# Result fetches released by per-column tile counts, with a third of the additions on GpSimd

**Profile.** The page is one execution under the profiler, slowest core; times in us unless marked ns, Lnnn a source line. Parts: engine busy times, 40 slices in busy tenths (PEclk is TensorE's granted clock), DMA queues, the critical chain, the costliest instruction groups (busy, mean ns, idle before and its releaser), DMA issues.

```text
span 514.6 us, 7330 instructions
## 1 busy us (share of the span) xinstructions
PE 425.2 (83%) x1981; PEld 325.8 (63%) x1981; DVE 358.5 (70%) x582; ACT 228.7 (44%) x614; POOL 228.5 (44%) x221
## 2 busy tenths in 40 slices
PE   5699987876879998999998999996977579988800
PEld 4598877765856676767776777774654357656600
DVE  2547941278579997999999999998721045468952
ACT  3543233211446444565577766653643044644400
POOL 2610175566416775764000000047857624575662
PEclk9558788899799999999999999999988669999955
DMA  8999925456534565658733334355666545455473
GB/s 192 337 351 390 409 100 193 144 179 218 182 94 153 184 212 173 193 187 235 212 108 91 103 100 111 100 145 159 198 174 188 143 115 140 135 172 167 119 220 92
DMA packets 65957, 91.55 MB, mean 178 GB/s; under 512 B 8448, under 2 KB 57344, under 8 KB 65664
## 3 DMA queue, kind: packets, MB, share of 16 engines
q1 hardware_dynamic: 54144, 63.02, 40.0%
q0 software_dynamic: 9216, 25.96, 16.2%
q10 hardware_dynamic: 2560, 2.10, 1.6%
HBM read 43.48 MB, written 47.57 MB: 177 GB/s over the span
## 4 chain that ended last, share of the span: by engine, by line
PE 63%; DVE 11%; issue 10%; another core or an unknown queue 5%; ACT 4%; DMA 2%; SPq 2%; POOL 1%; DVEq 0%; POOLq 0%; ACTq 0%
PE gate L929 22%; PE ps_y L952 16%; PE ps_y L945 5%; PE up L919 4%; PE misc L824 3%; PE misc L795 3%; PE ps_y L884 2%; PE gate L862 2%; DVE sc L1027 1%; PE misc L979 1%; DVE prod L1027 1%; SPq L404 1%; PE up L862 1%; PE ps_y L824 1%
## 5 line engine op out<-in xcount | busy, mean ns | idle before, releaser
L929 PE MATMUL gate<-wrec,xgT 128*128 x444 | 155.7, 474 | 5.7 <-DVE inter_s L1438 2.7
L564 POOL DMA_INDIRECT xs_dram<-xrow,slot_i x96 | 106.1, 1105 | 70.4 <-DMA xs_dram<-xrow,slot_i 26.5
L952 PE MATMUL ps_y<-wrec,interT 88*128 x444 | 116.2, 385 | 0.1
L584 POOL DMA_INDIRECT gat<-y_dram,slot_i x50 | 56.1, 1121 | 131.5 <-DMA y_dram<-y_s 101.5
L929 PEld LDWEIGHTS gate<-wrec,xgT 128*128 128x128 f32 x444 | 77.9, 196 | 32.0 <-issue 9.2
L1438 DVE SCALAR_TENSOR_TENSOR inter_s<-gate,xg,gate_s 128x176 f32<-128x176 f32 x111 | 43.7, 394 | 71.8 <-ACT gate_s L689 38.3
L952 PEld LDWEIGHTS ps_y<-wrec,interT 88*128 88x128 f32 x444 | 76.4, 192 | 7.2 <-issue 0.6
L709 ACT ACTIVATE y_s<-ps_y 128x256 f32<-128x256 f32 x108 | 41.4, 383 | 59.5 <-PE ps_y L952 38.0
L689 ACT ACTIVATE gate_s<-gate 128x176 f32<-128x176 f32 x111 | 35.4, 319 | 67.6 <-PE gate L929 49.0
L945 PEld LDWEIGHTS ps_y<-ident,inter_s 128*88 128x88 f32 x222 | 25.9, 124 | 62.3 <-issue 38.7
L945 PE MATMUL ps_y<-ident,inter_s 128*88 128x128 f32 x222 | 43.3, 278 | 24.7 <-issue 9.9
(11 more groups left out here) (200 smaller groups left out, 669.4 us busy)
## 6 DMA issues: line engine op xcount, KB each, us to landing
xg<-xs_dram SPq DMA_DIRECT2D x111, 136.0 KB
y_dram<-y_s SPq DMA_DIRECT2D x111, 128.0 KB
xs_dram<-zrow SPq DMA_DIRECT2D x1, 9384.0 KB, 34.8
wrec<-wexp SPq DMA_DIRECT2D x14, 608.0 KB
xs_dram<-zrow SPq DMA_DIRECT2D x14, 408.0 KB
xn_dram<-xrow SPq DMA_DIRECT2D x8, 256.0 KB
qkv<-xn_dram SPq DMA_DIRECT2D x8, 256.0 KB
xs_dram<-xrow,slot_i POOLq DMA_INDIRECT x96
```

What stands on the lines that cost most here:

```text
L564: nc.gpsimd.indirect_dma_start(xs_dram[0:DONE[max(d for d in DONE if d <= c)] * P, :], bass.IndirectOffsetOnAxis(slot_i[:, o:o + 1], 0), x ...
L584: nc.gpsimd.indirect_dma_start(places[place_of(n)][:, there:there + H], None, y_dram[0:DONE[max(d for d in DONE if d <= first)] * P, :], b ...
L929: last = nc.tensor.matmul(guA[t % 2][:, 0:2 * I], xgT[:, t % 2, k * P:(k + 1) * P], wrec[:, bass.ds(record + k * 2 * I, 2 * I)], start=(k ...
L952: last = nc.tensor.matmul(ps_y[:, t % 2 * 2 * H:t % 2 * 2 * H + H], interT[:, t % 2, k * P:(k + 1) * P], wrec[0:HALF, bass.ds(record + KT ...
```

**Old kernel.**

| | before |
|---|---|
| time, median of 3 runs | 514.77 us (510.76 to 515.63) |
| profiled execution, its time | 516.37 us |
| profiled execution, its span | 514.6 us |
| TensorE busy | 425.2 us (83%) |
| VectorE busy | 358.5 us (70%) |
| ScalarE busy | 228.7 us (44%) |
| GpSimd busy | 228.5 us (44%) |
| chain that ended last, by engine | PE 63%, DVE 11%, issue 10%, another core or an unknown queue 5% |

**Reference program.**

```python
xn = _layernorm(x, axis=-1)
x = x + attn(xn, ...) + ffn(xn, ...)

# ffn, on hs = xn.reshape(2048, 256)
topk_idx, topk_weight = _gate(hs, gate_weight, bias)      # 6 of 16 experts
comb = zeros((T, E)).at[arange(T)[:, None], topk_idx].add(topk_weight)
for e in range(E):
    inter = silu(hs @ gate_proj[e].T) * (hs @ up_proj[e].T)
    out = out + comb[:, e:e + 1] * (inter @ down_proj[e].T)
y = out + (silu(hs @ shared_gate_w.T) * (hs @ shared_up_w.T)) @ shared_down_w.T
```

**Change tried.**

1. From the routing's slots a count of tiles is worked out for each of the 16 columns: VectorE copies each row's largest slot, TensorE transposes, VectorE takes the maximum over the 128 rows and shifts it right by 7, and TensorE transposes the 16 counts into one row (`needs`). GpSimd loads a count into a register for each column of a fetch group and waits for the number of results written, five more than the tile's index, which stands in for that tile having been stored. ScalarE runs four small instructions behind the loop that raise the same semaphore once the last four stores have landed.
2. GpSimd adds the first 12 fetches (columns 0 to 5) itself, each two fetches behind its issue. VectorE adds the other 30: 18 inside the loop from tile 83 on, 12 behind it. The order of the places changes with it.
3. Results are stored over the sorted rows in `xs_dram` (row pitch 272 numbers in place of 256), and `y_dram` is gone.

```diff
 GROUPS = ((0, 3), (3, 6), (6, 9), (9, 12), (12, 14), (14, 15), (15, 16))
+OWN = 2 * TOP
 FEW, PLACES = 4, 7
-for _n in range(24):
-    ADD_AT.setdefault(76 + 14 * _n // 9, []).append(_n)
+for _n in range(3 * TOP):
+    ADD_AT.setdefault(83 + 14 * _n // 9 if _n < 2 * TOP else 92 + _n, []).append(OWN + _n)
+NEEDS_AT = 34
 def place_of(n):
-    return n % FEW if n < 2 * FEW else n % PLACES
+    return n % FEW if n < OWN + FEW else (FEW + n - OWN - FEW) % PLACES
...
             engine.wait_ge(norm_ok, (c1 - 1) // TILES + 1)
-            engine.wait_ge(added, TOP * sum(first < c1 for first, _ in GROUPS))
+            if GROUPS[OWN // TOP][0] < c1:
+                engine.wait_ge(added, TOP * sum(first < c1 for first, _ in GROUPS[OWN // TOP:]))
...
-                sp.dma_start(y_dram[t * P:(t + 1) * P, :], y_s[:, t % YRING, :]).then_inc(put[t % YRING], 16)
+                sp.dma_start(xs_dram[t * P:(t + 1) * P, 0:H], y_s[:, t % YRING, :]).then_inc(put[t % YRING], 16)
...
-            def stored(c):
-                for i in range(YRING):
-                    pool.wait_ge(put[i], 16 * len(range(i, DONE[c], YRING)))
+            def stored(first, last):
+                for c in range(first, last):
+                    need = pool.value_load(needs[0:1, c:c + 1], min_val=YRING + 1, max_val=NT + YRING)
+                    pool.wait_ge(needs_ok, 1)
+                    pool.wait_ge(y_sb, need)
+            def add_own(n):
+                first, last, _ = FETCHES[n]
+                acc = yacc[:, first * H:last * H]
+                pool.wait_ge(got[place_of(n)], 16 * fetched(n))
+                if n:
+                    pool.wait_ge(own_added, n)
+                nc.gpsimd.tensor_tensor(acc, acc, places[place_of(n)][:, 0:(last - first) * H], ALU.add).then_inc(own_added, 1)
+            pool.wait_ge(y_ok, NBLK)
+            pool.wait_ge(needs_ok, 1)
             for n, (first, last, k) in enumerate(FETCHES):
-                if k == 0 and first in DONE:
-                    stored(first)
-                if before_at(n) is not None:
-                    pool.wait_ge(added, before_at(n) + 1)
-                elif n >= FEW:
-                    pool.wait_ge(att_ok, 2 * B)
+                if k == 0:
+                    stored(first, last)
+                before = before_at(n)
+                if before is None:
+                    if n >= FEW:
+                        pool.wait_ge(att_ok, 2 * B)
+                elif before < OWN:
+                    pool.wait_ge(own_added, before + 1)
+                else:
+                    pool.wait_ge(added, before - OWN + 1)
...
+                if 2 <= n < OWN + 2:
+                    add_own(n - 2)
...
+            for t in range(NT - YRING, NT):
+                act.wait_ge(put[t % YRING], 16 * (t // YRING + 1))
+                act.wait_ge(y_sb, t + YRING)
+                nc.scalar.activation(idle[:, :], lane_f[:, :], ACT.Copy).then_inc(y_sb, 1)
...
+            def column_needs():
+                dve.wait_ge(latest_ps, 1)
+                do(nc.vector.tensor_reduce(until, misc[0][0:TOK, 0:P], AX.X, ALU.max))
...
+                do(nc.vector.tensor_scalar(until_i[:, :], until_i[:, :], 7, None, ALU.logical_shift_right))
...
+                nc.vector.tensor_scalar(until, until_i[:, :], YRING + 1.0, None, ALU.add).then_inc(until_ok, 1)
...
+                    dve.wait_ge(own_added, OWN)
                     dve.wait_ge(added, sums.value())
                     nc.vector.tensor_tensor(acc, acc, part.rearrange("p t c -> p c t"), ALU.add).then_inc(norm_ok, 1)
...
             for i, _ in enumerate(late):
                 if i % 2:
-                    add_results(sums.value())
-            for n in range(sums.value(), len(FETCHES)):
+                    add_results(OWN + sums.value())
+            for n in range(OWN + sums.value(), len(FETCHES)):
                 add_results(n)
```

More of the change, by code:

```diff
@@ L208, in build @@
         xs_dram = nc.dram_tensor("xs_dram", [NT * P, XW], F32).ap()
-        y_dram = nc.dram_tensor("y_dram", [NT * P, H], F32).ap()
         yacc = at("yacc", [P, TOK * H])
@@ L225, in build @@
         slot_i = at("slot_i", [P, KEEP * TOK], I32)
+        until_i = at("until_i", [TOK, 1], I32)
+        needs = at("needs", [1, TOK], I32)
         w_row = at("w_row", [1, RT], I32)
@@ L304, in build @@
         got = [sem(f"got{i}") for i in range(PLACES)]
-        added = sem("added")
+        added, own_added = sem("added"), sem("own_added")
+        latest_ok, latest_ps, until_ok, until_ps, needs_ok = (
+            sem("latest_ok"), sem("latest_ps"), sem("until_ok"), sem("until_ps"), sem("needs_ok"))
         masks, zeros, gen, stat = sem("masks"), sem("zeros"), sem("gen"), sem("stat")
@@ L329, in build @@
         row = cst[:, C_ROW:CONSTS]
+        latest, until = rstd, mv[0:TOK, 0, 0:1]
         begins = sc[:, 0:5 * (PARTS + 1) * NE].rearrange("p (n e) -> p n e", n=5)
@@ L582, in _ @@
                 for c in range(first, last):
                     o, there = c * KEEP + k, (c - first) * H
-                    nc.gpsimd.indirect_dma_start(places[place_of(n)][:, there:there + H], None,
-                                                 y_dram[0:DONE[max(d for d in DONE if d <= first)] * P, :],
+                    nc.gpsimd.indirect_dma_start(places[place_of(n)][:, there:there + H], None, xs_dram,
                                                  bass.IndirectOffsetOnAxis(slot_i[:, o:o + 1], 0)).then_inc(got[place_of(n)], 16)
+                if 2 <= n < OWN + 2:
+                    add_own(n - 2)
@@ L954, in down_tile, with latest_slots, columns_needed @@
                 last.then_inc(yt_ps, 1)
+            def latest_slots():
+                pe.wait_ge(latest_ok, 1)
+                nc.tensor.transpose(misc[0][0:TOK, 0:P], latest[:, :], ident[:, :]).then_inc(latest_ps, 1)
+            def columns_needed():
+                pe.wait_ge(until_ok, 1)
+                nc.tensor.transpose(misc[0][0:1, P:P + TOK], until, ident[0:TOK, 0:TOK]).then_inc(until_ps, 1)
             def transpose_attention(j):
@@ L1006, in _ @@
                     columns(t + 2)
+                if t == NEEDS_AT - 2:
+                    latest_slots()
+                if t == NEEDS_AT + 6:
+                    columns_needed()
                 for j in TRANSPOSES_AT.get(t, ()):
+                    if j == 0:
+                        pe.wait_ge(needs_ok, 1)
                     transpose_attention(j)
@@ L1285, in routing @@
                 nc.vector.tensor_scalar(ediag[:, :], ident[:, :], one, None, ALU.mult).then_inc(ediag_ok, 1)
+                nc.vector.tensor_copy(latest[:, :], area(EIGHT, KEEP * TOK).rearrange("p (c k) -> p c k", k=KEEP)[:, :, 0]
+                                      ).then_inc(latest_ok, 1)
                 yield
@@ L1294, in tile_experts @@
                 nc.vector.tensor_scalar(e_row[:, :], misc[0][0:1, 384:384 + RT], float(H), None, ALU.add).then_inc(rows_ok, 1)
+            def column_needs():
+                dve.wait_ge(latest_ps, 1)
+                do(nc.vector.tensor_reduce(until, misc[0][0:TOK, 0:P], AX.X, ALU.max))
+                yield
+                settle()
+                do(nc.vector.tensor_scalar(until_i[:, :], until, -1.0, None, ALU.add))
+                yield
+                settle()
+                do(nc.vector.tensor_scalar(until_i[:, :], until_i[:, :], 7, None, ALU.logical_shift_right))
+                yield
+                settle()
+                nc.vector.tensor_scalar(until, until_i[:, :], YRING + 1.0, None, ALU.add).then_inc(until_ok, 1)
+                for _ in range(5):
+                    yield
+                dve.wait_ge(until_ps, 1)
+                nc.vector.tensor_copy(needs[:, :], misc[0][0:1, P:P + TOK]).then_inc(needs_ok, 1)
             def mult(u):
@@ L1550, in _ @@
             late = normalise()
+            counting = column_needs()
             sets = [[dve.alloc_register(f"weight_of{s}_{i}") for i in range(4)] for s in range(2)]
@@ L1566, in _ @@
                     next(heads)
+                if t >= NEEDS_AT:
+                    next(counting, None)
                 for j in PROJECTIONS_AT.get(t - 1, ()):
```

**Outcome.** New time over old: 1.0334, so slower.

| | before | after |
|---|---|---|
| time, median of 10 runs each, on one chip | 514.65 us (510.35 to 515.63) | 530.75 us (526.94 to 535.58) |
| ratio, with its 95% interval | | 1.0334 (1.0295 to 1.0373) |
| profiled execution, its time and span | 516.37 us, 514.6 us | 525.42 us, 523.7 us |
| VectorE busy, GpSimd busy | 358.5 us, 228.5 us | 355.8 us, 253.0 us |

What follows compares the result with a forecast made beforehand. The tile loop, bound by TensorE and VectorE, and the tail behind it set the end. Last addition at 496 us plus 6.1 us of stores gave 502, 12 us less; predicted 503 us, range 494 to 513.

Steps and rivals of the forecast that it cites:

- The step that failed: GpSimd's idle 101.5 us before its first fetch: with true counts it starts earlier and fits twelve additions of about 1.8 us.
- The tail: Behind the loop, 25.6 us of fetches and additions: twelve additions left instead of eighteen, last at 496 us, 12 us less.
- The way to the other side that was named: In the attention, GpSimd's additions hold VectorE up by 22 us, tail gives back 12: about 525 us; slower overall 0.10.
- The thin stretch: Loop at 385 to 418 us, TensorE busy 21.0 of 33 us: loss of about 12 us may shrink, stay or move.

**Why the prediction was wrong.**

The forecast was 503 us and faster; the kernel took 530.75 us and was 3.3% slower.

**The main cause.** VectorE's first additions of fetched rows stand in its program at tile 83, which it reaches at 372.5 us, and the rows for the first of them land at 388.7 us. The steps of the next tiles stand behind these additions, so this and three more late fetches, 28.5 us of waiting, stopped the loop. The six tiles concerned took 64.1 us instead of 41.9 in the kernel before, 22.2 us more. Counted by tiles, 12.5 us of that are of the late fetches. The other 9.7 us are of a hold of ScalarE and TensorE that goes with indirect DMAs issued without a pause and became longer.

Two runs bear this out. With VectorE's additions put at tiles 92 to 109 and nothing else altered, the waits vanish, the three tiles with the hold take 23.6 us instead of 38.2, and the kernel takes 502.5 us where the kernel before takes 520.15 us on the same chip, a ratio of 0.965 instead of 1.033. With the later fetches issued only after the one before had landed, the hold was gone and the four waits stayed, 27.9 us; the three tiles with the late fetches still took 23.2 us, close to the 25.9 us of all of the change. So the late fetches cost about as much with the hold as without it.

**The step that failed.** The prediction said that with true counts GpSimd "starts earlier and fits its twelve additions in there", in the 101.5 us that it idled, and it gave VectorE's additions in the loop no wait for their rows. It checked that there was room and not when the room ends. The first fetch moved only from 339.9 to 312.4 us. From there twelve fetches of three indirect DMAs, at least 1.25 us each (3.75 us a fetch), and the ten additions of about 1.9 us that stand between them took 71 us. VectorE was due at tile 83 about 60 us after that start, and the wait that was put at nothing was 28.5 us. But for the new start, these sizes could be read from the trace before. When GpSimd's additions were cut to a third of their numbers, the waits fell from 28.5 to 14.7 us and the ratio from 1.033 to 1.017, which shows that they make the fetches late.

**The tail: right in kind, too large in size.** The forecast was 12 us less behind the loop; the trace gives 17.3 us from the last result to the end instead of 26.0, 8.7 us less. The last addition was put 7 us behind the last result and came 11.9 us behind it, since the last column's fetches still wait for VectorE to free their places. The gain comes from VectorE having twelve additions left instead of eighteen, and not from the counts alone: with the counts but no additions on GpSimd the tail was 26.1 us, and the kernel took 527.03 us against 520.15 us before.

**The way to the other side that was named.** The prediction feared that GpSimd's additions would hold VectorE up in the attention by 22 us. Some of that is there: an attention step that takes 1.22 us before takes 2.7 us beside an addition of GpSimd. But from the store of tile 60's result to that of tile 82, where GpSimd's additions run beside the attention, the loop took 66.1 us instead of 64.9. So the kernel became slower in another way than the one feared, and that the 525 us of that way lie near the measured 530.75 us is chance.

**The thin stretch.** The prediction left open whether the loss at 385 to 418 us, where fetches are dense, would shrink, stay or move. It moved and grew: ScalarE was held at 406 to 438 us, while thirty indirect DMAs were issued without a pause instead of 21. With fetches issued only after the one before had landed, ScalarE's 33.5 us of such waits went to none, but the time rose to 549.23 us, because nearly every addition then waited for its fetch. So the hold hangs on dense fetches. The kernel before has it too, with 28.5 us for the three tiles concerned instead of 38.2; its growth is the smaller part of the loss.

**What is left open.** Which part of the chip holds ScalarE and TensorE while indirect DMAs come without a pause was not found. Nor is it known what else a hold needs: 27 indirect DMAs without a pause from 339.9 to 379.3 us in the kernel before came with none. And no run leaves the long hold as it was and takes only the late fetches away: with the additions later the hold is shorter too.

**What to carry to other kernels.**

When work moves to an idle engine, compare two clocks: when that engine will deliver (its start plus every piece of its queue, the moved work included) and when the consumer's program asks for it. Room in the sum of idle time says nothing about that. A consumer that also has the steps of the main loop in its program passes its wait on to the loop. Set the place of such waits anew whenever the producer's pace changes; here that one line turned 3.3% slower into 3.5% faster.

**What the runs showed of the hardware that was not expected.**

- An addition on GpSimd and a step of VectorE with two tensors as inputs lengthen each other by nearly the time that they overlap. An addition of 128x1024 in the attention takes VectorE 1.22 us, all 12 times before, and 2.71 or 2.72 us the four times after that it starts while GpSimd adds. GpSimd's own goes from 1.82 to 2.15 us:

```profile
350.44 2.15 POOL L595 TENSOR_TENSOR yacc<-yacc,gat 128x768 f32<-128x768 f32 x1
350.96 2.72 DVE L1497 TENSOR_TENSOR qkv<-qkv,prod 128x1024 f32<-128x1024 f32 x1
```

GpSimd's addition ends 1.63 us after VectorE's begins, and VectorE's takes 1.5 us longer than alone. Two shorter overlaps in the same trace fit: 0.77 us of overlap came with 0.64 us more (1.86 us), and 0.45 us with 0.31 us more (1.53 us). In the same way GpSimd's addition takes 0.33 us longer where a step of VectorE still has 0.48 us to run when it starts. So, as far as these overlaps show, the one that starts second makes hardly any headway until the first has ended.

The Trainium skill (GPSIMD Engine Reference, 1. Specifications) says that GpSimd's SBUF interfaces are shared with VectorE and contend with instructions of VectorE that have two SBUF inputs, as this addition has; the trace agrees and gives the price, 1.5 us for this pair. The Trainium skill (GPSIMD Engine Reference, 3.1 Elementwise) puts an addition on GpSimd at 1.96 times VectorE's time, for 2048 numbers a partition; here 128x768 takes 1.82 us on GpSimd and 0.95 us on VectorE, 1.92 times.

- Runs of indirect DMAs issued every 1.25 to 1.3 us go with a hold of ScalarE and TensorE, although neither touches the fetched rows. Three runs and the holds with them end together: issue ends at 410.1, 433.6 and 416.5 us, and ScalarE is back at its pace at 413.5, 438 and 419.6 us (before, after, and after with later additions). With fetches issued one at a time the hold is gone. Full DMA engines are not the reason that shows: in the kernel before, during the run of 21 (388 to 414 us), they are busy 0.55 of the time and TensorE 15.0 of 26 us. During the earlier run of 27, one in 1.48 us (340 to 379 us), they are busy 0.59 of the time and TensorE 34.1 of 39 us.
